# A fused attention, dense and expert block: another order of residuals, routing, norms and bias splits, and Gelu's table loaded at the attention's end

## The diff under test

It reorders entries of the lists of all four compute engines between the end of the attention and the third group of layer 0; the first layer's groups 2 and 3 are no longer in a loop. On ScalarE a Gelu on the 4 columns of gap stands behind the last copy of the attention. On TensorE, dense_out waits for the hidden parts one by one. The context lines are cut to one on each side.

```diff
@@ -238,10 +238,12 @@
...
             for l in range(LAYERS):
-                for g in range(2):
+                once = 2 if l else CHUNKS
+                for g in range(once):
                     body(l, g)
-                with engine.Fori(2, CHUNKS) as g:
-                    body(l, g)
+                if once < CHUNKS:
+                    with engine.Fori(once, CHUNKS) as g:
+                        body(l, g)
@@ -596,9 +598,9 @@
...
             first_routing(2)
+            first_routing(3)
             gaps(1)
             weigh_experts(1, 1)
-            first_routing(3)
@@ -615,7 +617,7 @@
...
                     cuts = 2 * g, 2 * g + 1, 2 * g + 2
-                first = l == 0 and g == 1
+                first = l == 0 and g < 3
                 if r is not None and not first:
@@ -787,6 +789,7 @@
...
             copy_sums(B - 1)
+            nc.scalar.activation(gap[0:TP], gap[0:TP], ACT.Gelu)
@@ -856,23 +859,25 @@
...
                     if start:
+                        if e == 1:
+                            gate(0)
+                            split_xt(1, 1)
+                            third_norm(CHUNKS - 1)
+                        if e == 2:
+                            outer_norm(2)
+                        if e == 3:
+                            outer_norm(CHUNKS - 1)
+                    if second:
                         if e == 0:
-                            gate(0)
-                            third_norm(CHUNKS - 1)
-                        if e == 1:
-                            split_xt(1, 1)
-                            outer_norm(2)
-                        if e == 2:
-                            outer_norm(CHUNKS - 1)
-                        if e == 3:
                             gate(1)
                             split_xt(2, 2)
-                    if second:
-                        if e == 1:
+                        if e == 2:
                             split_xt(CHUNKS - 1, CHUNKS - 1)
...
                             gate(2)
-                    if e == 1 and r is not None and not start and not second:
+                    if l == 0 and g == 2 and e == 3:
+                        gate(3)
+                    if e == 1 and r is not None and not (l == 0 and g < 3):
                         gate(r[0])
@@ -1158,14 +1163,12 @@
...
             token_variances(LN_TWO, CHUNKS - 1)
+            dense_residual(1)
             outer_residual(0)
-            dense_residual(1)
             third_variances(1)
-            output_bias(2)
             routing_statistics(0)
+            dense_residual(2)
             outer_residual(1)
-            output_bias(3)
-            dense_residual(2)
             third_variances(2)
@@ -1215,22 +1218,25 @@
...
                         fold_b1(l + 1, 6, TP * CT)
+                    if start and e == 0:
+                        copy_b1(1, 7)
                     if start and e == 2:
...
                         rank_experts(1)
-                    if second and e == 1:
+                    if second and e == 2:
                         compare_experts(2)
...
                     if second and e == 3:
+                        split_xt(CHUNKS - 1, CHUNKS - 1)
+                    if l == 0 and g == 2 and e == 1:
                         compare_experts(CHUNKS - 1)
...
                     low_parts(l, g, e)
-                    if start and e == 0:
-                        outer_residual(CHUNKS - 1)
                     if start and e == 1:
                         split_xt(1, 1)
-                    if second and e == 2:
-                        split_xt(CHUNKS - 1, CHUNKS - 1)
+                        fold_b1(1, 7)
+                    if second and e == 1:
+                        split_xt(2, 2)
                     if e:
@@ -1238,19 +1244,23 @@
...
                             finish(g - 1)
-                        else:
+                        elif not second:
                             e_statistics(f[0], lambda i: y_grp[0:TP, i, :])
-                        if second:
-                            split_xt(2, 2)
                         if p is not None:
                             split_xt(p[0], p[2])
-                    if g == 0 and l < LAYERS - 1 and e == (1 if l else 0):
-                        copy_b1(l + 1, 6 if l else 7)
-                    if start and e == 1:
-                        fold_b1(1, 7)
-                        routing_statistics(2)
-                    if start and e == 3:
-                        routing_statistics(CHUNKS - 1)
+                    if second and e == 1:
+                        e_statistics(f[0], lambda i: y_grp[0:TP, i, :])
+                    if g == 0 and 0 < l < LAYERS - 1 and e == 1:
+                        copy_b1(l + 1, 6)
+                    if start:
+                        if e == 1:
+                            outer_residual(CHUNKS - 1)
+                        if e == 2:
+                            routing_statistics(2)
+                        if e == 3:
+                            routing_statistics(CHUNKS - 1)
+                    if l == 0 and g >= 2 and e == 3:
+                        output_bias(g)
                     if e == 2 and p is not None:
@@ -1520,10 +1530,10 @@
...
-                pe.wait_ge(ff1_act, (c + 1) * FT)
                 if c >= 2:
...
                 for q in range(FT):
+                    pe.wait_ge(ff1_act, c * FT + (q + 1))
                     last = mm(bank[2 + c % 2][:, 0:CW], l2_s[:, q, :], ffh[c][:, q, :], q == 0, q == FT - 1)
@@ -1708,9 +1718,9 @@
...
                         transposes_e(1, 1)
-                    if second and e == 1:
+                    if second and e == 2:
                         logits(2, 0, 2)
-                    if second and e == 3:
+                    if l == 0 and is_int(g, 2) and e == 1:
                         logits(CHUNKS - 1, 0, CHUNKS - 1)
@@ -1719,8 +1729,9 @@
...
                         logits(*p)
+                    if is_int(g, 0) and e == 1:
+                        pe.wait_ge(b2_ready, l + 1)
                     if start and e == 1:
-                        pe.wait_ge(b2_ready, LAYERS)
                         pe.wait_ge(normed[LN_THREE], CHUNKS - 1)
@@ -1729,7 +1740,7 @@
...
                         output(l - 1 if is_int(g, 0) else l, CHUNKS - 1 if is_int(g, 0) else g - 1, EXPERTS - 1)
-                    if start and e == 3:
+                    if second and e == 0:
                         transposes_e(2, 2)
```

## The computation

```python
# attention layer: tgt = layernorm(x), memory = ctx
x = _ln(tgt + sa, ln1_g, ln1_b)
...
x = _ln(x + ca, ln2_g, ln2_b)
ff = jax.nn.relu(x @ lin1_w.T + lin1_b) @ lin2_w.T + lin2_b      # 128 -> 512 -> 128
return _ln(x + ff, ln3_g, ln3_b)
...
def _moe_layer(x, rw, rb, g, b, w1, b1, w2, b2):                 # 4 experts, top 2
    logits = jnp.einsum('bsh,he->bse', x, rw) + rb
    probs = jax.nn.softmax(logits, axis=-1)
    vals, idx = jax.lax.top_k(probs, K)
    vals = vals / vals.sum(axis=-1, keepdims=True)
    mu = x.mean(axis=-1, keepdims=True)
    xc = x - mu
    xhat = xc * jax.lax.rsqrt((xc * xc).mean(axis=-1, keepdims=True) + EPS)
    xe = xhat[None] * g[:, None, None, :] + b[:, None, None, :]
    h = jax.nn.gelu(jnp.einsum('ebsh,ehf->ebsf', xe, w1) + b1[:, None, None, :], approximate=False)
    y = jnp.einsum('ebsf,efh->ebsh', h, w2) + b2[:, None, None, :]
    ...
x = x + jnp.tanh(g_xattn[0]) * _L0_xattn_ref(_layernorm(x, axis=-1), ctx_1024, ...)
x = x + jnp.tanh(g_ffn[0]) * _L0_ffn_ref(_layernorm(x, axis=-1), ...)       # 4 such layers
```

## Baseline

| | |
|---|---|
| median of 3 runs | 900.57 us |
| profiled execution, time | 900.55 us |
| profiled execution, span | 898.8 us |
| TensorE matmul busy | 852.6 us (95%) |
| VectorE, ScalarE, GpSimd busy | 69%, 65%, 67% |
| mean granted TensorE clock | 0.988 |

### Profiler output for the unedited kernel

One profiled execution on the slowest core, in us unless ns is written; L12 is line 12 of the kernel. 1 busy time (PEld: TensorE's weight loads), 2 busy tenths in 40 slices (PEclk: granted clock), 3 DMA queues, 4 the chain that ended last, 5 costly groups with the idle time before them and its releaser, 6 DMA issues. The chain is left out here.

```text
span 898.8 us, 36427 instructions
## 1 busy us (share of the span) xinstructions
PE 852.6 (95%) x16188; PEld 630.9 (70%) x16188; DVE 620.0 (69%) x1191; ACT 585.1 (65%) x791; POOL 598.6 (67%) x878
## 2 busy tenths in 40 slices
PE   4899999999999999999999877999999999999997
PEld 3467777777777777667775446887788778877776
DVE  6657667666666666666675775578778877887765
ACT  3656666666665676656664577577677767777774
POOL 6657765756755756657577577799878887886210
PEclk9999999999999999999999989899999999999999
DMA  8112122112122121121102000010101010000000
GB/s 299 35 37 72 38 72 71 41 69 72 38 72 71 38 72 44 66 72 38 37 4 96 1 2 1 2 48 1 48 1 49 1 48 2 1 0 2 12 11 21
DMA packets 10353, 38.37 MB, mean 43 GB/s; under 512 B 1112, under 2 KB 4824, under 8 KB 9184
## 3 DMA queue, kind: packets, MB, share of 16 engines
q1 hardware_dynamic: 9776, 35.39, 11.8%
q10 hardware_dynamic: 432, 0.81, 0.3%
HBM read 35.28 MB, written 0.92 MB: 40 GB/s over the span
## 5 line engine op out<-in xcount | busy, mean ns | idle before, releaser
L939 DVE TENSOR_REDUCE part_max<-psum 112x2 f32<-112x1000 f32 x192 | 230.4, 1200 | 131.9 <-PE psum L1269 131.9
L420 POOL TENSOR_TENSOR q_region<-q_region,ones 128x500 f16<-128x500 f32 x96 | 97.8, 1020 | 145.8 <-ACT q_region L664 145.8
L1181 DVE TENSOR_TENSOR q_region<-q_region 128x1792 f16<-128x1792 f32 x64 | 135.9, 2124 | 79.1 <-ACT q_region L850 78.8
L845 ACT ACTIVATE q_region<-psum,b_fold 128x448 f32<-128x448 f32 x256 | 145.7, 633 | 68.0 <-PE psum L1269 66.5
L731 ACT ACTIVATE q_region<-psum 125x1792 f32<-125x1792 f32 x96 | 159.7, 1663 | 45.4 <-PE psum L1269 45.4
L1269 PE MATMUL psum<-q_region 128*112 128x128 f16 (+2 forms) x1920 | 168.5, 246 | 0.0
L1269 PEld LDWEIGHTS psum<-q_region 128*112 128x112 f16 (+1 forms) x1920 | 128.3, 124 | 31.3 <-issue 0.8
L850 ACT CAST q_region<-q_region 128x1792 f16<-128x1792 f32 x64 | 107.9, 1686 | 2.0
L1269 PEld LDWEIGHTS psum<-q,q_region 32*125 32x125 f32 x3072 | 105.1, 184 | 0.2
L1269 PE MATMUL psum<-q,q_region 32*125 32x112 f32 x3072 | 104.5, 268 | 0.0
L1376 PE MATMUL psum<-q_region 125*32 125x56 f32 x6144 | 101.9, 215 | 0.0
(11 more groups left out here) (184 smaller groups left out, 1653.3 us busy)
## 6 DMA issues: line engine op xcount, KB each, us to landing
t<-in_ctx_t SPq DMA_DIRECT2D x32, 750.0 KB, 4.3
w_raw<-in_w SPq DMA_DIRECT2D x8, 1024.0 KB, 5.3
x_tm<-in_x SPq DMA_DIRECT2D x4, 224.0 KB, 6.8
out<-x_tm SPq DMA_DIRECT2D x4, 224.0 KB, 2.5
squares_s<-in_squares ACTq DMA_DIRECT2D x1, 576.0 KB, 4.8
dense_s<-in_dense SPq DMA_DIRECT2D x1, 512.0 KB, 11.4
rows_s<-in_rows ACTq DMA_DIRECT2D x1, 201.0 KB, 7.4
b_raw<-in_b SPq DMA_DIRECT2D x8, 2.0 KB
```

The costliest lines, as they stand in the source:

```text
L420: T(k16[par][:, keys], k32[par][:, keys], ones32[:, 0:1].to_broadcast([P, KW]), mul).then_inc(k16_done, 1)
L845: nc.scalar.activation(h32[par][:, q, :], bank[q][:, 0:CW], ACT.Gelu, scale=1.0 / WS, bias=b1_fold[l % 2][:, k:k + 1]).then_inc(gelu_done, 1)
L939: V.tensor_reduce(out=part_max[0:PAIR, st:st + 2, r], in_=psum[0:PAIR, 5:7, 0:KW], axis=AX.X, op=ALU.max).then_inc(max_read, 1)
L1181: V.tensor_tensor(h_lo[par], h32[par], h_hi[par], sub).then_inc(hlo_done, 1)
```

## Expected

TensorE sets the time, but from 484 to 568 us it waits for other engines. Taking off 16.6 us against 5.5 us of new waits gives a gain of 11 us: 889.5 us, 882 to 896.5 in 8 cases of 10.

## On the chip

Slower: a run takes 1.0% more time than it did.

| | before | after |
|---|---|---|
| median | 899.94 us (4 runs) | 909.68 us (4 runs, 907.71 to 911.69) |
| ratio | | 1.0104, 95% interval 1.0083 to 1.0126 |
| profiled execution, span | 898.8 us | 908.7 us |
| TensorE matmul busy | 852.6 us | 853.5 us |
| mean granted TensorE clock | 0.988 | 0.984 |

The account below looks back on a forecast made before the run.

Parts of the forecast that it names:

- What bounds the kernel, and that gains pass through: From 484 to 568 us TensorE waits for other engines; behind 562 us it is over 90% busy and moves up as a block.
- The wait for the bias rows, 3.3 us taken off: TensorE's 3.3 us wait for VectorE's copy of the bias rows goes, as the copy moves ahead of a residual.
- 4.5 of the 5.2 us for the low part of chunk 2: TensorE's 5.2 us wait for the low part of the third chunk's transposed input was to shrink by about 4.5.
- New waits, 5.5 us: Set against the gain: gate(1) needs GpSimd, which first finishes first_routing(3), held by transposes_e(2); ScalarE stops, TensorE soon after; 5.5 us.
- The dense stage, 2.5 us taken off: Of TensorE's 3.8 us of waits for dense residuals, 2.5 go, with dense_residual(1) ahead of outer_residual(0) on VectorE.
- The table load, 1.3 us taken off: An added 4-column activation draws ScalarE's 1.28 us table load to a place where ScalarE is idle, saving 1.3 us.
- 5 of the 8.6 us of clock: Lower granted TensorE clock after stretches with waits costs 8.6 us, partly inside the waits; an estimated 5 comes back.
- The queue of GpSimd and VectorE behind it: Strongest counter-case: GpSimd's queue becomes the chain, weigh_experts(1) and (3) waiting for later gates; two 8 us waits, lower clock, 904 us.

## Afterwards

### Why the prediction was wrong

The prediction was 889.5 us, within 882 to 896.5; the kernel took 909.68, 9.7 us slower and not 11 us faster.

**The main cause of the loss** is the order of two entries in GpSimd's list. The change put first_routing(3), the routed input of chunk 3, ahead of gaps(1), the gate's input of chunk 1, while ScalarE has gate(1), the tanh of this gap from which the routing weights are made, at the head of its list as soon as it is through with the first unit of the second group. first_routing(3) started at 552.3 us, the gap came at 561 and not at 547, ScalarE stopped for 11.5 us, and TensorE, which had been 6.9 us ahead of the kernel before, waited 11.0 us. With that order alone undone the kernel took 904.11 us, so 5.6 of the 9.7 us are its share there; with that order alone put into the kernel before, it took 907.69 against 899.95 us (ratio 1.0078, 1.0050 to 1.0105). The page "PSUM — Partial Sum Buffer" of the Trainium skill says, under "Engine vs sequencer instructions", that the queues of ScalarE, VectorE and GpSimd are strict first in, first out; the trace agrees: ScalarE's cast of chunk 2 stands behind the gate, and runs 0.1 us after it at 561.15, though TensorE had written its input by 552.

Point by point:

- **What bounds the kernel, and that gains pass through: right.** TensorE's busy time did not change (852.6 and 853.5 us), and from the fourth unit of layer 1 to the end the two kernels differ by only 1.1 us in 240, so what is won or lost ahead of it reaches the end.
- **The wait for the bias rows, 3.3 us taken off: right.** The stretch in which it lay, from the first to the second expert's output, went from 13.29 to 6.65 us, by 6.64, since the other waits and the lower clock in it went too. Two other traces with the old place of this copy had a wait of 2.1 us and a stretch of 10.6, so part of the 6.6 is the profile of before.
- **4.5 of the 5.2 us for the low part of chunk 2: right where it was, and lost one unit on.** The stretch up to the first output of the second group is 4.1 us shorter. The next is 11.1 us longer.
- **New waits, 5.5 us: this is the step that failed.** The prediction named the place: gate(1) needs GpSimd, which must finish first_routing(3) before it. But its 5.5 us came from no row, and it had first_routing(3) held by TensorE's transposes of chunk 2, while the trace of after shows it waiting for VectorE's statistics of chunk 3. One wait of 11.0 us came. The rows of the kernel before, of VectorE, then GpSimd, then ScalarE, had most of what was needed:

```profile
537.06 0.86 DVE L1102 BATCH_NORM_STATS2 e_stats_s<-y_tm 112x6 f32<-112x128 f32 x4
...
551.03 0.87 DVE L1102 BATCH_NORM_STATS2 e_stats_s<-y_tm 112x6 f32<-112x128 f32 x4
```

```profile
546.69 0.20 POOL L567 TENSOR_TENSOR gap<-halves 112x4 f32<-112x4 f32 x1
...
557.79 1.74 POOL L552 TENSOR_SCALAR z_grp<-y_tm,e_scale,e_shift 112x128 f32<-112x128 f32 x4
```

```profile
547.74 0.20 ACT L798 ACTIVATE gap<-gap 112x4 f32<-112x4 f32 x1
```

GpSimd's first_routing(3) ended at 559.5, since VectorE's statistics of chunk 3 came at 551.0. The five operations of gaps(1) take 1.2 us, so a swap puts the gap at 560.8. Behind the gate stand ScalarE's cast of chunk 2 (0.5 us), four Gelus (2.3) and a cast (1.7), then VectorE's low part (2.0) and split (0.6): an estimate from these rows has TensorE's transposes of chunk 3 at 568.1, where before they ran at 567.4. So nothing that TensorE gained ahead of them could be kept; after, they ran at 568.3. From them to the next output it then took 4.8 us instead of 2.7, the first of the hidden products in between running at about half the speed (a pair in 0.95 us and not 0.54). The change doesn't bring the statistics of chunk 3 forward either (551.36 after), though VectorE was free for them at 546.8: they wait for GpSimd's z_grp of chunk 2, whose own statistics the change issues one unit later:

```profile
542.73 0.87 DVE L1107 BATCH_NORM_STATS2 e_stats_s<-y_tm 112x6 f32<-112x128 f32 x4
```

With GpSimd's swap undone TensorE still waits 5.9 us, for z_grp of chunk 3.

- **The dense stage, 2.5 us taken off: the wrong sign.** VectorE does dense_residual(1) early, and the wait of 2.5 us is gone, but ScalarE's last dense input stands behind outer_norm(0), which hangs on outer_residual(0); TensorE waits 3.2 us for that. And dense_residual(2) waits 8.0 us for TensorE, with outer_residual(1) now behind it, so the routing statistics of chunk 1 come late (518.6 and not 516.3 us), and dense_residual(3), for which TensorE waits 1.8 us, stands behind them. The stage took 36.35 and not 33.20 us. This order alone, in the kernel before, gave 902.03 against 900.96 us (ratio 1.0024, 1.0003 to 1.0046). The same order differs by up to 1.6 us between single profiles (33.2 to 34.8 us in three with the old one, 34.9 to 36.4 in five with the new one), so a cost of 1 to 2 us is what can be said.
- **The table load, 1.3 us taken off: moved, and no gain to be seen.** The load of 1.28 us sits at 483.29 instead of 519.34, and the first Gelu starts 1.45 us behind the first hidden product and not 2.13. But from the last dense transposes to the first output it is 9.19 us where it was 8.77, and the first hidden products ran at the lower clock (0.95 us for a pair that took 0.54 before).
- **5 of the 8.6 us of clock: not given back in the end.** In the stretch of the first outputs the granted clock rose from 0.84 to 0.92. The new waits brought the lower clock with them. Around the wait of 11.0 us the granted clock was 0.73, and the mean of the span fell from 0.988 to 0.984.
- **The queue of GpSimd and VectorE behind it: left out of the sum.** The prediction has this only as the way to the other side, with 904 us. In the fourth group 4.0 us are lost, 2.4 up to its first output and 1.6 up to its second. The first part: VectorE splits the biases of layers 2 and 3 at the ends of the third and fourth groups, where its low part is what TensorE waits for. With GpSimd's swap undone these waits were 4.1 us and the median 904.11; with the splits back in the dense stage as well, 1.6 us and 901.95, though the intervals of the two overlap (ratios 1.0013 to 1.0061 and 0.9989 to 1.0042). The other part is a second stop of ScalarE, 5.1 us for the gap of layer 1's first chunk, where before it was 2.6; GpSimd started its weight pieces 8 us later, at 580.0 and not 571.9. With GpSimd's swap undone they start at 574.0, this stop is 1.9 us and the 1.6 us are gone. With the swap alone in the kernel before it stayed at 2.6, so it takes the swap and the other moves together. At the start of layer 1 another 1.9 us go: a wait of 1.2 us for the low part behind the last of those splits, and one of 1.5 us instead of 0.7 for VectorE's folded biases. The second stays in every kernel that keeps the rest of the change; its cause was not followed.

With GpSimd's order, the bias splits and the dense order undone together, and all else of the change kept, the kernel took 899.59 against 900.96 us (0.9976 to 1.0008): the rest of the change is neither a gain nor a loss that these runs can tell. The moves that brought TensorE forward in the first group (from its first output to that of the second group it took 24.9 us instead of 35.4) were in the main spent on waiting for GpSimd: in that kernel 5.9 us for z_grp of chunk 3 remain. What remains open is whether VectorE's routing statistics of chunk 2, one unit later than before (542.7 and not 537.1 us), are what keeps GpSimd from being earlier. The traces point that way, as the statistics of chunk 3 wait for what hangs on them; no run moved them alone.

### What to carry to other kernels

When a change brings one engine forward, list for each wait behind it which entry releases it, and when that entry itself could start; if its own inputs don't move, the gain ends there. A short operation that another engine has at the head of its list (here a gap of 112x4 that takes 0.2 us) must not stand behind a long one whose input isn't there yet: one such pair cost 7.7 us by the medians. Price a "new wait" from the start times of the releasing entries in the old trace, and add what stands behind it on each list up to the waiting engine. A single trace can misplace a stage by over 1 us; the old order's dense stage took from 33.2 to 34.8 us.

### What the runs showed of the hardware

GpSimd's operations on 112x4 elements mostly take 0.20 us, but now and then 2.0. In the cases shown here, VectorE's low part (two SBUF inputs, 2.0 us) runs at that time, and the two end within 0.1 us of each other. The kernel before, GpSimd and then VectorE:

```profile
562.76 0.20 POOL L544 TENSOR_TENSOR e_var<-m_diff,v_sum 112x4 f32<-112x4 f32 x1
...
564.20 2.07 POOL L546 TENSOR_TENSOR e_stds<-e_var,e_scale 112x4 f32<-112x4 f32 x1
```

```profile
564.20 2.02 DVE L1181 TENSOR_TENSOR q_region<-q_region 128x1792 f16<-128x1792 f32 x1
```

It goes the other way too: after, VectorE's comparison of 112x64 elements takes 1.22 us at 610.85, beside GpSimd's weight split of 1.16 us at 610.82, and 0.23 at 538.97. The page "SBUF — State Buffer" of the Trainium skill says in "SBUF: two separate sides" that a VectorE operation with two SBUF inputs and a GpSimd operation that reads SBUF take a shared pair of ports as an exclusive lock for a whole instruction. These pairs agree with it. So GpSimd's chain of a dozen short steps lost 1.7 to 1.9 us at one or another of them, as with the 1.98 us at 543.84 and the 1.91 us at 552.32 of after, and that was no term of the prediction.
